# Two-layer relational graph convolution on one core: bias of layer 1 moved from TensorE to ScalarE's evictions

## The chip, the cores and the metric

The kernel runs on one core of a Trainium2 chip. The metric is the time of one execution in device microseconds (us). Three runs of the kernel before gave 3044.21 to 3046.74 us, median 3046.16.

## The reference

Nodes x [100000, 256], 25000 edges sorted by destination, 16 relations. Layernorm and relu come first, then two layers, and x is added at the end. Each layer is

```python
out = x @ root + bias                       # root [256, 256]
for r in range(16):                         # mean over the incoming edges of type r
    s   = segment_sum(x[src] * mask_r, dst)
    cnt = segment_sum(mask_r, dst)
    h   = s / maximum(cnt, 1)
    out = out + blockdiag(W[r]) applied to h   # 64 blocks of 4 x 4
```

with relu between the layers: `x = relu(layer(x, W1, root1, bias1)); x = layer(x, W2, root2, bias2)`. Most nodes have no edge, so for them only the dense part counts: relu(h @ root1 + bias1) @ root2 + bias2 + x.

## The kernel before

A setup block sorts out edge kinds and splits the weights: each root matrix into a high part rounded to fp32r and a low remainder (L469 to L472), each bias into bf16 parts that stand in several rows of bias1_parts, so that one bf16 matmul against a tile of ones adds the bias in fp32 quality.

Then one block with 197 steps works on two things at once. Step g handles group g of 512 nodes (the dense part, both layers), and a pair of tiles of 128 edges: steps 0 to 97 the edge part of layer 1 (the first loop), steps 98 to 195 that of layer 2 (the second loop). A third block corrects the rows of nodes that have edges.

Each engine has its own instruction queue, whose order is written out in a function step(g, r, layer) for each; engines wait for each other by counting semaphores. The steps are software-pipelined by hand: statistics and the normalized tile hn are made two groups ahead, the transposed tile one group ahead.

The dense part of a group in TensorE (PE): bias_one (L1017) opens both PSUM banks P1[0], P1[1] (one for each half of the 256 features of layer 1's output, 512 nodes wide) with a bias matmul each; layer_one (L1021) adds 6 matmuls to each, since hT and root1 both come as a high and a low part. It signals mm1_done once, after both banks. turn_nodes (L1008) transposes the next group. layer_two (L1033) multiplies with root2 in three parts, of which parts 0 and 1 read o1T_hi and part 2 reads o1T_lo. In layer 1, PE then transposes the edge tile he into P1[0] (L1111), and after ScalarE has copied that to hTe (L980) multiplies it with root1 into P1[1] (L1126). The next step's first PE work is expand (L1045).

ScalarE (ACT), in this order of its step: copy of psrc (L955, layer 1), sums (L939), the square roots for nodes (L902) and edges (L906, layer 1), save_o1 (L928: one relu eviction of both banks, 128x1024, to o1T_hi, rounded to fp32r), save_hT (L922, to hT_hi), node_norm (L908: hn, 4 instructions), and in layer 1 edge_norm (L915: he, 2) and hTe (L980); then scale_h (L941: h_scaled) and sums.

VectorE (DVE), in its order: product (L810: PSUM from expand times h_scaled), carry, bn_stats of nodes (L786) and of edges (L793, layer 1), reciprocals, o1_low_part (L843: o1T_lo = max(psum, 0) - o1T_hi), hT_low_part (L835), the second product, the residual addition (L876), carry, and masks (L827, same_dst).

GpSimd (POOL) adds up the messages (L715, L718) and issues the indirect DMAs: in layer 1 gathers of x and scatters of a table, in layer 2 reads of that table (L740) and gathers of layer 1's sums (L748), for which h_scaled waits. SP issues all other DMAs.

## Time and profile before

| what | value |
|---|---|
| median of three runs | 3046.16 us |
| the profiled execution's own time | 3044.13 us |
| its span, first to last instruction | 3042.4 us |
| PE busy | 2661.7 us (87%) |
| DVE busy | 2262.7 us (74%) |
| POOL busy | 2203.1 us (72%) |
| ACT busy | 1683.1 us (55%) |
| mean granted TensorE clock | 0.99 |

The span holds the setup (until about 140 us), the first loop (until about 1375), the second (until about 2475) and the third block. Shares of busy time are averages over all of these. PE is TensorE's matmuls, PEld its weight loads, which overlap them; the end of a matmul is modelled. An engine's idle time before an instruction is put down to what released it.

### The profile page before, as it was taken

The page shows a single profiled execution, that of the slowest core. Times are in us where ns is not written, and L with a number is a line of the kernel's source. Part 1 is how long each engine was busy: PE and PEld are TensorE (multiplying, and loading weights), DVE is VectorE, ACT ScalarE, POOL GpSimd, SP SyncE. Part 2 cuts the span into 40 slices and gives each one's busy share as a digit, 9 for nine tenths or more (in the row PEclk, how much of TensorE's full clock was granted, in tenths as well). Part 3 has the DMA queues.
Part 4 walks back from the last instruction along what each step waited for, and adds up shares of the span by engine and source line. Part 5 has one row for each costly group of instructions (what it writes and reads, how often), then busy time and mean ns, then how long its engine had stood idle before and what let it go on. Part 6 is the DMA issues. An engine that isn't in the chain of part 4 may idle for free. (4 is left out here: it accounts for less than half of the span.)

```text
span 3042.4 us, 68061 instructions
## 1 busy us (share of the span) xinstructions
PE 2661.7 (87%) x15844; PEld 2058.5 (68%) x16089; DVE 2262.7 (74%) x3605; ACT 1683.1 (55%) x3431; POOL 2203.1 (72%) x2209
## 2 busy tenths in 40 slices
PE   0199999999999999997999999989998968888886
PEld 0177777777777777775666666666666648888886
DVE  6677777777777777775888788878887856666665
ACT  0166666666666666664555555545555536666664
POOL 7366666666666666665888888888888868888886
PEclk9999999999999999998999999999999979999999
DMA  0344444444444444444666566655555545555553
GB/s 20 101 147 150 148 148 148 148 152 151 148 149 150 151 151 151 151 145 130 175 172 176 167 172 172 172 167 170 171 169 171 171 126 185 186 188 186 188 186 129
DMA packets 333159, 474.54 MB, mean 156 GB/s; under 512 B 72742, under 2 KB 263569, under 8 KB 332714
## 3 DMA queue, kind: packets, MB, share of 16 engines
q1 hardware_dynamic: 264114, 374.12, 37.0%
q0 software_dynamic: 68992, 99.82, 13.6%
q8 instruction: 21, 0.34, 0.1%
q14 instruction: 32, 0.26, 0.0%
HBM read 265.45 MB, written 209.94 MB: 156 GB/s over the span
## 5 line engine op out<-in xcount | busy, mean ns | idle before, releaser
L715 POOL TENSOR_TENSOR half<-prod 128x512 f32<-128x512 f32 x392 | 503.7, 1285 | 299.3 <-DVE prod L814 274.7
L814 DVE TENSOR_TENSOR prod<-banks,h_scaled 128x1024 f32<-128x1024 f32 x392 | 477.6, 1218 | 258.1 <-PE banks L1045 171.5
L912 ACT ACTIVATE hn<-x_sb,nnmr,nrstd 128x256 f32<-128x256 f32 x784 | 406.7, 598 | 0.8 <-DVE nnmr L801 0.8
L939 ACT ACTIVATE sums<-banks 128x256 f32<-128x256 f32 x392 | 148.7, 379 | 397.7 <-DVE msg L823 389.8
L718 POOL TENSOR_TENSOR msg<-half 128x256 f32<-128x256 f32 x392 | 287.6, 734 | 98.3 <-POOL half L715 95.1
L748 POOL DMA_INDIRECT h1in<-sum,idx_sum x196 | 305.7, 1560 | 54.4 <-issue 49.3
L1064 PE MATMUL banks<-msg,same_dst 128*128 128x256 f32 x784 | 255.3, 407 | 82.9 <-DVE same_dst L831 72.7
L846 DVE SCALAR_TENSOR_TENSOR o1T_lo<-banks,o1T_hi 128x1024 fp32r<-128x1024 f32 x196 | 240.0, 1224 | 96.5 <-ACT o1T_hi L931 96.5
L1025 PE MATMUL banks<-hT_hi,root_hi 128*128 128x512 f32 x784 | 284.0, 443 | 1.1 <-DVE hT_lo L838 1.1
L786 DVE BATCH_NORM_STATS2 nbn<-x_sb 128x6 f32<-128x512 f32 x392 | 259.9, 704 | 19.4 <-DMA x_sb<-in_x 13.5
L724 POOL DMA_INDIRECT xe<-in_x,ecol x196 | 192.0, 979 | 102.3 <-issue 61.5
L740 POOL DMA_INDIRECT idx_sum<-last_edge_of,ecol x196 | 193.1, 985 | 80.8 <-issue 63.5
L1037 PE MATMUL banks<-root_hi,o1T_hi 128*128 128x256 f32 x1568 | 246.4, 299 | 3.2 <-ACT o1T_hi L931 3.2
L1045 PE MATMUL banks<-w_parts,etab 64*128 64x512 bf16 x784 | 236.7, 382 | 12.2 <-issue 8.2
L1025 PE MATMUL banks<-hT_lo,root_hi 128*128 128x512 f32 x784 | 247.4, 396 | 0.0
L1025 PE MATMUL banks<-hT_hi,root_lo 128*128 128x512 f32 x784 | 247.1, 397 | 0.0
L1226 POOL DMA_INDIRECT xd<-in_x,idx_xd x196 | 206.5, 1054 | 53.2 <-issue 30.5
L876 DVE TENSOR_TENSOR x_sb<-banks,x_sb 128x1024 f32<-128x1024 f32 x196 | 237.9, 1214 | 5.7 <-PE banks L1037 4.4
L731 POOL DMA_INDIRECT last_edge_of<-ecol x196 | 198.5, 1013 | 59.5 <-issue 59.5
L838 DVE TENSOR_TENSOR hT_lo<-banks,hT_hi 128x1024 fp32r<-128x1024 f32 x196 | 237.9, 1214 | 0.4 <-ACT hT_hi L925 0.4
L1037 PEld LDWEIGHTS banks<-root_hi,o1T_hi 128*128 128x128 f32 x1568 | 208.5, 189 | 42.6 <-issue 28.6
L1064 PEld LDWEIGHTS banks<-msg,same_dst 128*128 128x128 f32 x784 | 118.4, 190 | 174.6 <-issue 174.2
(172 smaller groups left out, 6186.4 us busy)
## 6 DMA issues: line engine op xcount, KB each, us to landing
x_sb<-in_x SPq DMA_DIRECT2D x196, 512.0 KB
out<-x_sb SPq DMA_DIRECT2D x196, 512.0 KB
sum<-sums SPq DMA_DIRECT2D x196, 256.0 KB
p_src<-psrc_out SPq DMA_DIRECT2D x98, 256.0 KB
h1in<-p_src SPq DMA_DIRECT2D x98, 256.0 KB
s1d<-sum SPq DMA_DIRECT2D x98, 256.0 KB, 2.9
s2d<-sum SPq DMA_DIRECT2D x98, 256.0 KB
etab<-edge_table SPq DMA_DIRECT2D x196, 32.0 KB
```

Of the source, the lines that this page charges most:

```text
L715: G.tensor_tensor(half[:, :], prod[:, u, 0:2 * D], prod[:, u, 2 * D:4 * D], op=ALU.add).then_inc(half_ready, 1)
L718: G.tensor_tensor(msg[:, er % 2, u, :], half[:, 0:D], half[:, D:2 * D], op=ALU.add).then_inc(msg_ready, 1)
L748: pool.indirect_dma_start(out=h1in[:, er % 2, u, :], out_offset=None, in_=sum1, in_offset=at(idx_sum[:, er % 2, u:u + 1]), compute_op=ALU. ...
L786: last = V.bn_stats(nbn[:, q:q + 2, :].rearrange("p q s -> p (q s)"), x_sb[:, r % 4, q:q + 2, :].rearrange("p q d -> p d q"))
L814: V.tensor_tensor(prod[:, u, :].rearrange("p (i b o) -> p i b o", o=DB, i=DB), psum[3][:, :].rearrange("p (i b o) -> p i b o", o=DB, i=DB) ...
L838: V.tensor_tensor(hT_lo[:, :, :, :].rearrange("f k q p -> f q k p"), psum[0][:, :].rearrange("f (q k p) -> f q k p", q=Q, k=K), hT_hi[:, : ...
L846: V.scalar_tensor_tensor(out=o1T_lo[:, :, :, :].rearrange("f k q p -> f (k q p)"), in0=psum[1][:, :], scalar=0.0, in1=o1T_hi[:, :, :, :].b ...
L876: V.tensor_tensor(x_g, psum[2][:, :], x_g, op=ALU.add).then_inc(res_ready, 1)
L912: last = A(hn[:, q, :], x_sb[:, r % 4, q, :], ACT.Relu, scale=nrstd[:, q:q + 1], bias=nnmr[:, q:q + 1])
L1025: last = mm(P1[m][:, :], w[:, k, m * P:(m + 1) * P], h[:, k, :, :].rearrange("f q p -> f (q p)"), start=False, stop=(n == len(terms) - 1))
L1037: last = mm(OUT[q // 2][:, (q % 2) * D:(q % 2 + 1) * D], o1[:, k, q, :], w[:, k, :], start=False, stop=(part == 2 and k == K - 1), skip_gr ...
L1064: mm(XT[u][:, 0:D], same_dst[:, er % 2, u, :], msg[:, er % 2, u, :], start=True, stop=True).then_inc(agg_done, 1)
```

## The change

Layer 1's bias is no longer added by matmuls. ScalarE adds it while it evicts, one PSUM bank (one half of the features) at a time, since the bias of each half is another column; a second ScalarE instruction per half takes the bias off the rounded high part, into a new tile o1_less, and VectorE forms the low part of each half as max(psum, -bias) - (hi - bias). PE's layer_one signals each bank by itself, and counts of the semaphores mm1_done, o1_hi_ready and o1_lo_ready double. The bias matmul for the edge part (L1121) stays. The diff, cut to its core:

```diff
--- before.py
+++ after.py
@@ -75,6 +75,7 @@
         root1_sb = sb("root1_sb", [P, K, D])
         root2_sb = sb("root2_sb", [P, K, D])
         bias1_col = sb("bias1_col", [P, K])
+        minus_bias1 = sb("minus_bias1", [P, K])
         bias1_parts = sb("bias1_parts", [P, 2 * D], BF16)
         bias2_parts = sb("bias2_parts", [P, 2 * D], BF16)
 
@@ -466,6 +467,7 @@
                     settle()
                     dve.sem_inc(kinds_ready, 1)
                     dve.wait_ge(consts_in, 15 * 16)
+                    do(V.tensor_scalar(minus_bias1[:, :], bias1_col[:, :], -1.0, None, ALU.mult))
                     for whole, hi, lo in ((root1_sb, root1_hi, root1_lo), (root2_sb, root2_hi, root2_lo)):
                         do(V.tensor_copy(hi[:, :, :], whole[:, :, :]))
                         settle()
@@ -557,6 +559,8 @@
         same_dst = sb("same_dst", [P, 2, 2, P])
         prod = sb("prod", [P, 2, W])
         half = sb("half", [P, W // 2])
+        o1_less = sb("o1_less", [P, K, Q * P])
+        o1_less_ready = sem("o1_less_ready")
         msg = sb("msg", [P, 2, 2, D])
         sums = sb("sums", [P, 2, 2, D])
 
@@ -834,17 +838,17 @@
 
                 def hT_low_part(n):
 
-                    waits(dve, "dve", (hT_hi_ready, n + 1), (mm1_done, n))
+                    waits(dve, "dve", (hT_hi_ready, n + 1), (mm1_done, 2 * n))
                     V.tensor_tensor(hT_lo[:, :, :, :].rearrange("f k q p -> f q k p"),
                                     psum[0][:, :].rearrange("f (q k p) -> f q k p", q=Q, k=K),
                                     hT_hi[:, :, :, :].bitcast(F32).rearrange("f k q p -> f q k p"),
                                     op=ALU.subtract).then_inc(hT_ready, 1)
 
-                def o1_low_part(g):
-
-                    waits(dve, "dve", (o1_hi_ready, g + 1), (mm2_done, g))
-                    V.scalar_tensor_tensor(out=o1T_lo[:, :, :, :].rearrange("f k q p -> f (k q p)"), in0=psum[1][:, :], scalar=0.0,
-                                           in1=o1T_hi[:, :, :, :].bitcast(F32).rearrange("f k q p -> f (k q p)"),
+                def o1_low_part(g, m):
+
+                    waits(dve, "dve", (o1_less_ready, 2 * g + m + 1), (mm2_done, g))
+                    V.scalar_tensor_tensor(out=o1T_lo[:, m, :, :].rearrange("f q p -> f (q p)"), in0=P1[m][:, :],
+                                           scalar=minus_bias1[:, m:m + 1], in1=o1_less[:, m, :],
                                            op0=ALU.max, op1=ALU.subtract).then_inc(o1_lo_ready, 1)
 
                 def step(g, r, layer):
@@ -864,7 +868,8 @@
                     if layer == 1 and next_pair(g, 1):
                         edge_root(e + 1)
                     if has_nodes(g):
-                        o1_low_part(g)
+                        o1_low_part(g, 0)
+                        o1_low_part(g, 1)
                     if not known(g) or g + 1 < GROUPS:
                         hT_low_part(g + 1)
                     if has_pair(g):
@@ -921,14 +926,18 @@
 
                 def save_hT(n):
 
-                    waits(act, "act", (xT_done, n + 1), (mm1_done, n))
+                    waits(act, "act", (xT_done, n + 1), (mm1_done, 2 * n))
                     A(hT_hi[:, :, :, :].rearrange("f k q p -> f q k p"),
                       psum[0][:, :].rearrange("f (q k p) -> f q k p", q=Q, k=K), ACT.Copy).then_inc(hT_hi_ready, 1)
 
-                def save_o1(g):
-
-                    waits(act, "act", (mm1_done, g + 1), (mm2_done, g), (o1_lo_ready, g))
-                    A(o1T_hi[:, :, :, :].rearrange("f k q p -> f (k q p)"), psum[1][:, :], ACT.Relu).then_inc(o1_hi_ready, 1)
+                def save_o1(g, m):
+
+                    waits(act, "act", (mm1_done, 2 * g + m + 1), (mm2_done, g), (o1_lo_ready, 2 * g))
+                    A(o1T_hi[:, m, :, :].rearrange("f q p -> f (q p)"), P1[m][:, :], ACT.Relu,
+                      bias=bias1_col[:, m:m + 1]).then_inc(o1_hi_ready, 1)
+                    waits(act, "act", (o1_hi_ready, 2 * g + m + 1))
+                    A(o1_less[:, m, :], o1T_hi[:, m, :, :].bitcast(F32).rearrange("f q p -> f (q p)"), ACT.Identity,
+                      bias=minus_bias1[:, m:m + 1]).then_inc(o1_less_ready, 1)
 
                 def save_sums(e, er, u, layer):
 
@@ -967,7 +976,8 @@
                     if layer == 1 and next_pair(g, 1):
                         edge_std(e + 1)
                     if has_nodes(g):
-                        save_o1(g)
+                        save_o1(g, 0)
+                        save_o1(g, 1)
                     if not known(g) or g + 1 < GROUPS:
                         save_hT(g + 1)
                     if not known(g) or g + 2 < GROUPS:
@@ -1014,17 +1024,13 @@
                             last = T(XT[q // 2][:, at:at + P], hn[:, q, k * P:(k + 1) * P], ident[:, :])
                     last.then_inc(xT_done, 1)
 
-                def bias_one():
-                    for m in range(K):
-                        mm(P1[m][:, :], bias1_parts[:, m * P:(m + 1) * P], ones[:, :], start=True, stop=False)
-
                 def layer_one():
                     terms = [(k, w, h) for w, h in ((root1_hi, hT_hi), (root1_lo, hT_hi), (root1_hi, hT_lo)) for k in range(K)]
                     for m in range(K):
                         for n, (k, w, h) in enumerate(terms):
                             last = mm(P1[m][:, :], w[:, k, m * P:(m + 1) * P], h[:, k, :, :].rearrange("f q p -> f (q p)"),
-                                      start=False, stop=(n == len(terms) - 1))
-                    last.then_inc(mm1_done, 1)
+                                      start=(n == 0), stop=(n == len(terms) - 1))
+                        last.then_inc(mm1_done, 1)
 
                 def bias_two():
                     for a in range(2):
@@ -1071,16 +1077,14 @@
                         expand(e, er, 0, layer)
                     if layer == 2 and has_nodes(g):
 
-                        waits(pe, "pe", (o1_lo_ready, g), (hTe_ready, PAIRS), (psrc_ready, PAIRS))
-                        bias_one()
+                        waits(pe, "pe", (o1_lo_ready, 2 * g), (hTe_ready, PAIRS), (psrc_ready, PAIRS))
                     if at_end:
                         aggregate(PAIRS - 2, PAIRS - 2, 1, 1)
                     elif second_sums(g):
                         aggregate(e - 2, er - 2, 1, layer)
                     if layer == 1:
 
-                        waits(pe, "pe", (o1_lo_ready, g), (hTe_ready, e), (psrc_ready, e))
-                        bias_one()
+                        waits(pe, "pe", (o1_lo_ready, 2 * g), (hTe_ready, e), (psrc_ready, e))
                     if has_nodes(g):
 
                         waits(pe, "pe", (hT_ready, g + 1))
@@ -1096,10 +1100,10 @@
 
                         waits(pe, "pe", (res_ready, g))
                         bias_two()
-                        waits(pe, "pe", (o1_hi_ready, g + 1))
+                        waits(pe, "pe", (o1_hi_ready, 2 * g + 2))
                         layer_two(0)
                         layer_two(1)
-                        waits(pe, "pe", (o1_lo_ready, g + 1))
+                        waits(pe, "pe", (o1_lo_ready, 2 * g + 2))
                         layer_two(2).then_inc(mm2_done, 1)
 
                     waits(pe, "pe", (hT_ready, g + 2 if not known(g) or g + 1 < GROUPS else GROUPS))
```

## Rows read from the trace of the kernel before

**Rows 1.** Windows: us; busy us (count) of PE, PEld, DVE, ACT, POOL; clock; DMA; GB/s

```profile
90.00:1325.00 1235.00, 1168.81 (x6500) 872.95 (x6594) 952.90 (x1542) 772.14 (x1518) 764.64 (x761) 1.00 0.45 148
1400.00:2400.00 1000.00, 903.24 (x5070) 655.52 (x5161) 808.32 (x1179) 515.70 (x998) 828.57 (x726) 0.99 0.60 169
2480.00:2500.00 20.00, 5.39 (x24) 5.05 (x25) 5.73 (x10) 3.26 (x7) 11.55 (x17) 0.50 0.51 164
2600.00:2700.00 100.00, 85.64 (x673) 81.49 (x681) 62.53 (x128) 60.67 (x145) 82.86 (x111) 1.00 0.58 185
```

**Rows 2.** Line L980: count, min/median/max ns, first and last start

```profile
L980 ACT ACTIVATE hTe<-banks x98: 597/598/599, 154.7 to 1372.0; 128x512 f32<-128x512 f32 x98
```

**Rows 3.** Timeline, one step of the first loop: start, us, engine, line, instruction, count

```profile
1011.66 1.22 DVE L814 TENSOR_TENSOR prod<-banks,h_scaled 128x1024 f32<-128x1024 f32 x1 [1.66 <-PE banks L1045]
...
1011.94 0.59 PE L1019 MATMUL banks<-ones,bias_parts 128*128 128x512 bf16 x2
...
1012.18 0.82 PE L1025 MATMUL banks<-hT_hi,root_hi 128*128 128x512 f32 x2
...
1015.73 1.02 ACT L931 ACTIVATE o1T_hi<-banks 128x1024 fp32r<-128x1024 f32 x1
...
1019.52 1.09 ACT L919 ACTIVATE he<-xe,enmr,erstd 128x256 f32<-128x256 f32 x2
...
1019.98 0.60 PE L1111 MATMUL banks<-ident,he 128*128 128x128 f32 x4
...
1020.73 0.60 ACT L980 ACTIVATE hTe<-banks 128x512 f32<-128x512 f32 x1
...
1021.47 1.97 PE L1126 MATMUL banks<-root_sb,hTe 128*128 128x256 f32 x8
...
1023.37 0.60 PE L1045 MATMUL banks<-w_parts,etab 64*128 64x512 bf16 x2
```

**Rows 4.** Timeline, steps of the second loop (DVE's first product, then one step)

```profile
1477.48 1.22 DVE L814 TENSOR_TENSOR prod<-banks,h_scaled 128x1024 f32<-128x1024 f32 x1 [0.45 <-ACT h_scaled L949]
...
1904.17 0.67 PE L1064 MATMUL banks<-msg,same_dst 128*128 128x256 f32 x2 [0.80 <-DVE same_dst L831]
...
1904.74 1.23 DVE L814 TENSOR_TENSOR prod<-banks,h_scaled 128x1024 f32<-128x1024 f32 x1 [0.67 <-ACT h_scaled L949]
...
1908.25 1.01 ACT L931 ACTIVATE o1T_hi<-banks 128x1024 fp32r<-128x1024 f32 x1
...
1909.16 1.02 ACT L925 ACTIVATE hT_hi<-banks 128x1024 fp32r<-128x1024 f32 x1
...
1909.43 1.23 DVE L846 SCALAR_TENSOR_TENSOR o1T_lo<-banks,o1T_hi 128x1024 fp32r<-128x1024 f32 x1 [0.42 <-ACT o1T_hi L931]
...
1910.58 1.22 DVE L838 TENSOR_TENSOR hT_lo<-banks,hT_hi 128x1024 fp32r<-128x1024 f32 x1
...
1914.36 0.59 DVE L831 TENSOR_SCALAR same_dst<-banks,ecol 128x128 f32<-128x128 f32 x2
...
1915.92 1.22 DVE L814 TENSOR_TENSOR prod<-banks,h_scaled 128x1024 f32<-128x1024 f32 x1 [0.97 <-ACT h_scaled L949]
```

**Rows 5.** Groups by shape, ACT and DVE: busy us, mean ns, idle before

```profile
L912 ACT ACTIVATE hn<-x_sb,nnmr,nrstd 128x256 f32<-128x256 f32 x784 | 406.7, 598 | 0.8 <-DVE nnmr L801 0.8
...
L949 ACT ACTIVATE h_scaled<-he,ecol 128x256 f32<-128x256 f32 x196 | 87.8, 498 | 0.1
...
L1341 ACT ACTIVATE o1T_hi<-banks,bias_col 128x256 fp32r<-128x256 f32 x196 | 81.5, 467 | 2.2 <-PE banks L1367 2.2
...
L902 ACT ACT_TABLE_LOAD x1 | 1.3, 1283 | 134.5 <-DVE nbn L786 134.5
...
L1296 DVE TENSOR_TENSOR o1T_lo<-o1T,o1T_hi 128x512 fp32r<-128x512 f32 x98 | 68.1, 695 | 54.3 <-ACT o1T L1341 53.8 <-issue 0.5
```

**Rows 6.** Timeline of ACT in the setup steps

```profile
144.21 1.08 ACT L919 ACTIVATE he<-xe,enmr,erstd 128x256 f32<-128x256 f32 x2
145.44 0.91 ACT L949 ACTIVATE h_scaled<-he,ecol 128x256 f32<-128x256 f32 x2
```

## The prediction

> **What bounds it now.** I read busy time by stage first, then one step of each loop in the timeline. The kernel has a loop over 98 steps with the edge part of layer 1, a loop over 98 steps with the edge part of layer 2, and a third loop that the change leaves alone. The first has TensorE busy for 1169 of 1235 us; in the second no engine is full: PE 903, POOL 829, DVE 808 of 1000 us [rows 1]. Busy shares don't decide here, since each step is a ring of waits. So I look for the ring that closes last in each loop.
>
> *First loop.* The eviction L980, once a step, runs from 154.7 to 1372.0 in 98 instances, so the period is 1217.3/97 = 12.55 us [rows 2]. One step of the timeline shows the ring [rows 3]: PE's expansion L1045, DVE's product L814 (which waits for it), the statistics of DVE behind it, then ACT in the order of its queue: the root of the variance, o1T_hi at 1015.73, hT_hi, hn, he (1019.52 to 1020.61), hTe at 1020.73, PE's L1126 at 1021.47 and the next expansion at 1023.37. PE looks full, but this ring through ACT has nearly no room: hTe starts 0.15 after PE's transpose L1111 ends (1020.58), and had ACT been the limit, it would have started 0.10 before the end of he, at 1020.51. ACT has thus **0.22 us of room per step**. (ACT instructions that follow each other overlap by 0.10: o1T_hi at 1908.25 lasts 1.01 and hT_hi starts at 1909.16 [rows 4].)
>
> *Second loop.* From 1477.48 to 1915.92 the first product of the step runs 41 times, 40 periods of 10.96 us [rows 4]. DVE's own chain, from that product at 1904.74 through the node statistics, ACT's o1T_hi, o1T_lo, hT_lo, the second product, the residual and the masks (end 1914.95), takes 10.21; then DVE sits idle 0.97 until h_scaled comes, which waits for a gather that POOL issued. POOL's queue, which holds the gathers, seems to set the period (829 us busy of 1000, without the gaps between its DMA issues), and DVE has **about 0.75 us of room** on average (10.96 less 10.21).
>
> **The change, part by part.**
>
> *Removed: the bias matmuls L1019*, two per step. In the first loop they start at 1011.94; the L1025 matmuls behind them end 0.82 after 1012.18, and as a pair of these takes 0.63 when it isn't held up, they were held until 1012.37. So they cost PE 0.43 per step, 42 us over 97 periods, if PE is what the step waits for. But they stand behind the expansion L1045 and beside the ring through DVE and ACT, not in it: once that ring has no room, their time becomes idle time of PE. In the second loop they fall into PE's wait for the masks (0.80 idle before L1064 [rows 4]): worth nothing before and after. PE's waits stay where they were.
>
> *Added: ACT's section.* Instead of one eviction (start to hT_hi's start: 0.91), ACT runs hi(0), less(0), hi(1), less(1), and each less waits for the end of the hi ahead of it. Nothing of this can start early. PE finishes the first half some 1.4 us before the second, but save_o1 stands in ACT's queue behind the two root instructions, which wait for DVE's statistics, and both halves are done when it gets there. Durations:
> - hi: the third loop evicts 128x256 with this same bias column in 0.467 [rows 5]. 256 more columns cost half of what 512 cost between hTe (0.60) and o1T_hi (1.02), 0.21: **0.68**. Lower bound 0.60, the half eviction without bias [rows 2]; upper bound 0.71, as for less.
> - less: no row has Identity. It reads SBUF and takes one column as operand; h_scaled does so too, 0.498 for 256 columns [rows 5], so 0.21 more: **0.71**. Lower bound 0.60; upper bound that of hn with two such operands, 0.598 + 0.21 = 0.81.
> - the wait of ACT for itself: in the setup he ends at 145.29 and h_scaled, which reads it, starts at 145.44: **0.15** [rows 6]; upper bound 0.17, the step from ACT's o1T_hi to DVE's o1T_lo [rows 4].
>
> From the start of the section: hi(0) 0 to 0.68, less(0) 0.83 to 1.54, hi(1) 1.44 to 2.12, less(1) 2.27 to 2.98, hT_hi from 2.88. **The section grows from 0.91 to 2.88, by 1.97 us.**
>
> The Trainium skill ("ScalarE: Activation LUTs", What ACT_TABLE_LOAD costs) gives 280 ns plus 0.833 ns per column for an ACTIVATE whose bias is a pointer. By that both kinds would take 0.71, the section 2.93, and the time would be an estimated 9 us above my sum.
>
> *Moved: DVE's low part*, in two halves. A half costs about 0.70 (L1296, 128x512 [rows 5]). Half 0 (from 1.71) is hidden behind ACT; half 1 runs 3.15 to 3.85, beside hT_hi (2.88 to 3.90), so it is hidden too. hT_lo starts 0.17 after hT_hi, at 4.07; it started 2.33 after the section's start (1910.58 against 1908.25). **DVE's chain grows by 1.74.** Were the halves not hidden, they would add 0.2. The column minus_bias1 is one tiny DVE operation in the setup: nothing.
>
> *Behind ACT's section* stand hT_hi, hn, he, hTe, h_scaled and sums; behind DVE's stand hT_lo, the second product, the residual, carry and masks. In the first loop the hTe route takes the delay: 1.97 less 0.22 of room is 1.75 a step, a period of 14.30. The next latest there is PE: layer_two waits for the hi halves, which are complete 2.12 after the section's start where o1T_hi took 1.02, so L1111, now 4.25 after that start, moves to 5.35, or to 5.4 for hT_lo (4.07 + 1.22 and a wait). It ends 0.6 later, and hTe could start at 6.15 by PE but only at 4.78 + 1.97 = 6.75 by ACT. The order holds by 0.6 us. **97 x 1.75 = 170 us.**
>
> In the second loop DVE's chain becomes 10.21 + 1.74 = 11.95, above POOL's 10.96: 0.99 a step, **97 x 0.99 = 96 us**. POOL then idles, and the gathers land before they are wanted.
>
> **Sum.** 170 + 96 = 266. The profiled execution took 3044.1 (span 3042.4, 1.7 around it), 2.0 under the median of 3046.2. So 3044.1 + 266 + 2.0, rounded up for the setup and the steps at the borders: **3313 us**, 8.8% slower.
>
> **Rivals.**
>
> *A. ACT's section is hidden, and PE gives back its 0.43* (the other side: faster). It needs the section to fit into ACT's room of 0.22 in the first loop. For it: ACT is busy only 772 of 1235 us and PE 95% [rows 1]. Against it: the 0.12 us between he and hTe shows that ACT's free time lies elsewhere, in front of the statistics. It decides at a growth of 0.22 us; above that, each 0.01 costs 1 us. Time: 3046 - 42 = 3004. Chance 0.03.
>
> *B. Only the first loop grows.* POOL, or the landing of its gather, holds the second loop if DVE's chain has more slack than I read, for instance if hT_lo were late now for another reason. Against it: hT_lo follows o1T_lo without a gap now. Time: 3046 + 170 = 3216. Chance 0.05.
>
> *C. Identity needs another function table.* At least two loads of 1.283 us [rows 5] in each of 196 steps, on ACT's path: 503 more, 3816. For it: nothing in this kernel uses Identity. Against it: Sqrt, Relu and Copy alternate under one load in the whole run. Chance 0.02. The Trainium skill (same page, Table sets) says that cheap functions, identity among them, stand in every set; by that this rival is out, and no row here shows it.
>
> *D. The clock falls.* PE's work would spread over 14.3 us instead of 12.55. Between 2480 and 2500 us, with PE mostly waiting (5.4 us of work), the granted clock was 0.50, the level of 1.2 GHz; in the third loop, with 14% of PE's time in gaps, it stayed at 1.00, 2.4 GHz [rows 1], and the gaps that I expect are as short as those. At the lower level, L1126 alone would take 1.9 us more on the ring of the first loop: 97 x 1.9 = 184, so about 3497. Chance 0.02. The Trainium skill ("TensorE: Matmul & The Clock Gate", Part 1) lets the clock follow how busy PE has been; it is this rule that the rival rests on.
>
> Remaining 0.02: something not in the profile, slower by an amount that I can't price.
>
> **Numbers.** The forecast (both loops grow) has 0.86. Its bounds: with 0.60 for all four instructions, hT_hi starts at 2.50, 0.38 less on each of 194 periods, 74 us less, 3239; with 0.71 and 0.81 and waits of 0.17, it starts at 3.18, 0.30 more, 58 us, 3371. I take 3235 to 3375; the rivals lie outside with 0.14 in all. Differences under 0.2% (6 us) can't be told from none. Faster 0.03 (A), same 0.01, slower 0.96.
>
> **What would show it.** First loop: L980 period near 14.3, he followed by hTe with no gap, PE idle ahead of L1126 or L1111, PE's clock still near 1.00. Second loop: no idle time of DVE before the first product, period near 12.0, POOL waiting for products. Both: hi 0.68, less 0.71, 0.15 between hi and less. It would be wrong if hTe still followed PE's L1111 in the first loop, if DVE still waited for h_scaled in the second, or if table loads appear.

## The result, and the profile after

The changed kernel takes 3311.1 us (3308.1 to 3312.7), the kernel before 3045.5 beside it: a ratio of 1.087, 95% interval 1.085 to 1.089. The forecast was 3313. Its profiled execution has a span of 3311.0 us and took 3312.7, the longest of the four; that of the kernel before took 3044.1, less than each of its four runs (3044.2 to 3046.7).

By windows, the first and the second loop of the kernel after (columns as in [rows 1]):

```profile
160.00:1500.00 1340.00, 1185.71 (x6264) 841.53 (x6357) 954.17 (x1590) 910.32 (x1775) 748.74 (x749) 1.00 0.41 132
1570.00:2700.00 1130.00, 932.75 (x5061) 694.52 (x5153) 861.04 (x1312) 706.89 (x1314) 860.79 (x755) 0.97 0.56 156
```

PE is now 88% busy in the first loop where it was 95%, and 83% in the second where it was 90%. All engines got more idle except ACT, which got the work: 68% against 63%, and 63% against 52%. The granted clock fell in the second loop, from 0.99 to 0.97; the forecast had placed that risk in the first loop only.

The line that stands for the period of the first loop (columns as in [rows 2]):

```profile
L990 ACT ACTIVATE hTe<-banks x98: 569/575/598, 157.9 to 1545.4; 128x512 f32<-128x512 f32 x98
```

(1545.4 - 157.9)/97 = 14.304 us, against 12.549 before. For the second loop I take the gather into h1in, which also runs through all its pairs: from 1568.8 to 2726.2, 11.93 us a period, against 1394.9 to 2461.0, 10.99, before. So 170.2 us come from the first loop and 91.3 from the second. The remaining 7 of the 268.6 us of span lie at the borders: the first hTe comes 3.2 later, the stretch between the loops is 0.5 longer, and 3.4 more follow the last gather, behind which the last steps of the second loop are still to run.

One step of the first loop after, in the timeline (compare [rows 3]):

```profile
1010.26 0.69 ACT L936 ACTIVATE o1T_hi<-banks,bias_col 128x512 fp32r<-128x512 f32 x1
...
1011.07 0.72 ACT L939 ACTIVATE o_less<-o1T_hi,minus_bias 128x512 f32<-128x512 f32 x1
...
1011.69 0.67 ACT L936 ACTIVATE o1T_hi<-banks,bias_col 128x512 fp32r<-128x512 f32 x1
...
1012.48 0.73 ACT L939 ACTIVATE o_less<-o1T_hi,minus_bias 128x512 f32<-128x512 f32 x1
1012.50 1.19 PE L1043 MATMUL banks<-root_hi,o1T_hi 128*128 128x256 f32 x8 [1.10 <-ACT o1T_hi L936]
...
1013.11 1.01 ACT L930 ACTIVATE hT_hi<-banks 128x1024 fp32r<-128x1024 f32 x1
...
1014.29 1.23 DVE L842 TENSOR_TENSOR hT_lo<-banks,hT_hi 128x1024 fp32r<-128x1024 f32 x1
...
1015.81 0.63 PE L1115 MATMUL banks<-ident,he 128*128 128x128 f32 x4 [0.20 <-issue]
1015.99 1.08 ACT L924 ACTIVATE he<-xe,enmr,erstd 128x256 f32<-128x256 f32 x2
...
1016.97 0.57 ACT L990 ACTIVATE hTe<-banks 128x512 f32<-128x512 f32 x1
...
1017.69 1.97 PE L1130 MATMUL banks<-root_sb,hTe 128*128 128x256 f32 x8 [0.21 <-ACT hTe L990]
```

The reader is to see two things. ACT's section, from the first hi (L936) at 1010.26 to hT_hi at 1013.11, takes 2.85 us where it took 0.91. And the link that comes last ahead of hTe is another one now: he ends at 1017.07 and hTe starts at 1016.97, overlapped as ACT's instructions are here when they wait for nothing else. Before, hTe followed PE's transpose by 0.15; now the transpose starts at 1015.81 and is long done. PE waits twice in this step: 1.10 us for the hi halves, and 0.21 for hTe ahead of its last eight matmuls.

One step of the second loop after, in the timeline (compare [rows 4]):

```profile
2019.85 1.20 DVE L818 TENSOR_TENSOR prod<-banks,h_scaled 128x1024 f32<-128x1024 f32 x1
...
2020.02 0.67 PE L1070 MATMUL banks<-msg,same_dst 128*128 128x256 f32 x2 [1.27 <-DVE same_dst L835]
...
2023.40 0.69 ACT L936 ACTIVATE o1T_hi<-banks,bias_col 128x512 fp32r<-128x512 f32 x1
...
2025.62 0.73 ACT L939 ACTIVATE o_less<-o1T_hi,minus_bias 128x512 f32<-128x512 f32 x1
...
2026.25 1.00 ACT L930 ACTIVATE hT_hi<-banks 128x1024 fp32r<-128x1024 f32 x1
2026.52 0.75 DVE L850 SCALAR_TENSOR_TENSOR o1T_lo<-banks,minus_bias,o_less 128x512 fp32r<-128x512 f32 x1 [0.67 <-ACT o_less L939]
...
2027.49 1.22 DVE L842 TENSOR_TENSOR hT_lo<-banks,hT_hi 128x1024 fp32r<-128x1024 f32 x1 [0.22 <-ACT hT_hi L930]
...
2031.29 0.59 DVE L835 TENSOR_SCALAR same_dst<-banks,ecol 128x128 f32<-128x128 f32 x2
...
2031.80 1.20 DVE L818 TENSOR_TENSOR prod<-banks,h_scaled 128x1024 f32<-128x1024 f32 x1
```

DVE's first product starts at 2019.85 and again at 2031.80, both times right behind the masks (2031.29 and 0.59 more). The 0.97 us of idle time ahead of it is gone: DVE's chain sets this loop, and PE waits 1.27 for the masks where it waited 0.80. From the section's start (2023.40) to hT_lo it is 4.09 us in this step and 4.03 in that of the first loop (1010.26 to 1014.29), before 2.33.

POOL, whose queue the prediction took for what holds the second loop of the kernel before, shows the same change. Its waits from 1700 to 2300 us, the kernel before and the kernel after (us in total, times, longest; one row of each):

```profile
POOL half L715 <- POOL msg L718: 9.0, 54, 0.2
POOL half L719 <- DVE prod L818: 51.4, 44, 1.5
```

Before, POOL never waited for a product there, and its few other waits are for its own instructions, for the issue of a DMA or 0.3 us at most for PE: its queue set the period of 10.99. Afterwards it waited for DVE's product 44 times.

Groups by shape of the kernel after, ACT and DVE (columns as in [rows 5]):

```profile
L939 ACT ACTIVATE o_less<-o1T_hi,minus_bias 128x512 f32<-128x512 f32 x392 | 283.8, 724 | 46.8 <-ACT o1T_hi L936 0.4
L936 ACT ACTIVATE o1T_hi<-banks,bias_col 128x512 fp32r<-128x512 f32 x392 | 265.5, 677 | 2.2 <-PE banks L1031 1.6
...
L907 ACT ACT_TABLE_LOAD x1 | 1.3, 1283 | 135.3 <-DVE nbn L790 135.3
...
L850 DVE SCALAR_TENSOR_TENSOR o1T_lo<-banks,minus_bias,o_less 128x512 fp32r<-128x512 f32 x392 | 294.4, 751 | 332.4 <-ACT o_less L939 332.4
```

hi takes 0.677 us, less 0.724, DVE's half 0.751, and Identity caused no table load: the one load of the run is that of the first square root.

### The profile page after: what moved, and what is told of

The parts are those of the page before. It is cut to its first block and busy times, and to the rows that moved or that the text cites. A ratio compares the mean times of both kernels' runs of the same rounds, so it can differ in the third digit from the quotient of the medians.

```text
span 3311.0 us, 69284 instructions
## 1 busy us (share of the span) xinstructions
PE 2692.0 (81%) x15453; PEld 2054.2 (62%) x15697; DVE 2326.3 (70%) x3802; ACT 2021.6 (61%) x4019; POOL 2202.4 (67%) x2209
## 5 line engine op out<-in xcount | busy, mean ns | idle before, releaser
L850 DVE SCALAR_TENSOR_TENSOR o1T_lo<-banks,minus_bias,o_less 128x512 fp32r<-128x512 f32 x392 | 294.4, 751 | 332.4 <-ACT o_less L939 332.4
L1070 PE MATMUL banks<-msg,same_dst 128*128 128x256 f32 x784 | 269.0, 426 | 169.5 <-DVE same_dst L835 122.1
L1043 PE MATMUL banks<-root_hi,o1T_hi 128*128 128x256 f32 x1568 | 237.0, 293 | 113.6 <-ACT o1T_hi L936 113.4
L1043 PEld LDWEIGHTS banks<-root_hi,o1T_hi 128*128 128x128 f32 x1568 | 201.1, 189 | 198.1 <-issue 194.9
L939 ACT ACTIVATE o_less<-o1T_hi,minus_bias 128x512 f32<-128x512 f32 x392 | 283.8, 724 | 46.8 <-ACT o1T_hi L936 0.4
L1031 PE MATMUL banks<-hT_hi,root_hi 128*128 128x512 f32 x784 | 287.4, 449 | 5.8 <-DVE hT_lo L842 2.4
L1070 PEld LDWEIGHTS banks<-msg,same_dst 128*128 128x128 f32 x784 | 120.8, 194 | 272.8 <-issue 271.8
L936 ACT ACTIVATE o1T_hi<-banks,bias_col 128x512 fp32r<-128x512 f32 x392 | 265.5, 677 | 2.2 <-PE banks L1031 1.6
L1031 PE MATMUL banks<-hT_hi,root_lo 128*128 128x512 f32 x784 | 258.4, 412 | 0.0
L1031 PE MATMUL banks<-hT_lo,root_hi 128*128 128x512 f32 x784 | 253.2, 405 | 0.0
```

Source lines behind the costliest of these rows:

```text
L850: V.scalar_tensor_tensor(out=o1T_lo[:, m, :, :].rearrange("f q p -> f (q p)"), in0=P1[m][:, :], scalar=minus_bias1[:, m:m + 1], in1=o1_les ...
L936: A(o1T_hi[:, m, :, :].rearrange("f q p -> f (q p)"), P1[m][:, :], ACT.Relu, bias=bias1_col[:, m:m + 1]).then_inc(o1_hi_ready, 1)
L939: A(o1_less[:, m, :], o1T_hi[:, m, :, :].bitcast(F32).rearrange("f q p -> f (q p)"), ACT.Identity, bias=minus_bias1[:, m:m + 1]).then_inc( ...
L1031: last = mm(P1[m][:, :], w[:, k, m * P:(m + 1) * P], h[:, k, :, :].rearrange("f q p -> f (q p)"), start=(n == 0), stop=(n == len(terms) - 1))
L1043: last = mm(OUT[q // 2][:, (q % 2) * D:(q % 2 + 1) * D], o1[:, k, q, :], w[:, k, :], start=False, stop=(part == 2 and k == K - 1), skip_gr ...
L1070: mm(XT[u][:, 0:D], same_dst[:, er % 2, u, :], msg[:, er % 2, u, :], start=True, stop=True).then_inc(agg_done, 1)
```

## The experiments

Times are medians beside runs of the kernel before on the same chip; "period" is that of the first or the second loop, read from the line of hTe and that of the gather into h1in. Before: 12.55 and 10.99. Changed kernel: 14.30 and 11.93. The row of e6_early has three of its four executions (3124.1, 3155.6, 3169.2), and its ratio is of their mean; the fourth took 3177.4, and its profile is the one from which the two periods are read.

| run | time, us | ratio to before (95% interval) | first period | second period |
|---|---|---|---|---|
| e1_no_bias | 3035.3 | 0.997 (0.996 to 0.998) | 12.43 | 11.00 |
| e3_bias_back | 3310.3 | 1.088 (1.086 to 1.089) | 14.31 | 11.90 |
| e4_spare | 3155.8 | 1.037 (1.035 to 1.039) | 13.37 | 11.27 |
| e2_order | 3275.7 | 1.076 (1.075 to 1.078) | 13.84 | 12.02 |
| e5_order_bias | 3229.4 | 1.060 (1.058 to 1.061) | 13.84 | 11.52 |
| e6_early | 3155.6 | 1.033 (1.028 to 1.039) | 12.89 | 11.98 |
| e8_early_bias | 3097.1 | 1.017 (1.015 to 1.018) | 12.99 | 11.05 |
| e7_folded | 3027.2 | 0.993 (0.992 to 0.994) | 12.34 | 11.00 |
| e9_fewer_waits | 3007.9 | 0.987 (0.986 to 0.989) | 12.12 | 10.99 |

### The removal alone, and the removal undone

e1_no_bias, the kernel before without the bias matmuls of the dense part:

```diff
-                                      start=False, stop=(n == len(terms) - 1))
+                                      start=(n == 0), stop=(n == len(terms) - 1))
...
-                        bias_one()
...
-                        bias_one()
```

> The kernel before without the bias matmuls of the dense part of layer 1, and nothing else (the output lacks bias1 there). Theory (rings): the first loop has 0.22 us of room in its ring through ACT, so its period falls from 12.55 only to 12.33 although PE loses 0.43 us of work; the second loop keeps its period, as the matmuls lay in a wait. 97 x 0.22 = 21 us less, about 3024. Rival (PE's work is what counts in the first loop): 97 x 0.43 = 42 us less, about 3004. Rival (they never cost anything): no change.

It took 3035.3, 9 us less: half of what I expected. The rival with the full 42 us is out, and so is the one without any change, since the interval ends at 0.998. Line hTe of this kernel (columns as in [rows 2]):

```profile
L980 ACT ACTIVATE hTe<-banks x98: 597/597/598, 155.3 to 1360.8; 128x512 f32<-128x512 f32 x98
```

Its timeline, one step of the first loop:

```profile
1016.35 0.70 PE L1064 MATMUL banks<-msg,same_dst 128*128 128x256 f32 x2
...
1017.05 0.30 PEld L1025 LDWEIGHTS banks<-hT_hi,root_hi 128*128 128x128 f32 x2 [0.41 <-issue]
...
1017.63 0.63 PE L1025 MATMUL banks<-hT_hi,root_lo 128*128 128x512 f32 x2
...
1020.73 1.01 ACT L931 ACTIVATE o1T_hi<-banks 128x1024 fp32r<-128x1024 f32 x1
...
1021.86 1.02 PEld L1037 LDWEIGHTS banks<-root_hi,o1T_hi 128*128 128x128 f32 x8 [0.28 <-issue]
```

The same place in the kernel before:

```profile
1011.35 0.70 PE L1064 MATMUL banks<-msg,same_dst 128*128 128x256 f32 x2
...
1012.84 0.62 PE L1025 MATMUL banks<-hT_hi,root_lo 128*128 128x512 f32 x2
```

Two things show. In e1_no_bias, behind L1064 at 1016.35, the queue of weight loads stands idle for 0.41 on issue ahead of layer_one: two groups of waits lie between the two in PE's queue, and the bias matmuls had covered part of that time. From L1064 to the second pair of L1025 matmuls it is 1.28 us, where the kernel before has 1.49, so the removal saves PE 0.21 and not 0.43. And of the 0.21 only 0.12 reached the period. The weight loads of layer_two now stand idle 0.28 us before 1021.86; the row puts that down to issue, but the first of them starts 0.12 behind the end of o1T_hi (1021.74), as an instruction does that waited for it. I read that as a second ring, ACT's o1T_hi to layer_two to the transpose to hTe, which I had not looked at. That its room was 0.12 us is worked out from the period; no run moves this link alone.

e3_bias_back, the changed kernel with the two matmuls back at their place, as work that layer_one then starts over:

```diff
+                def bias_one():
+                    for m in range(K):
+                        mm(P1[m][:, :], bias1_parts[:, m * P:(m + 1) * P], ones[:, :], start=True, stop=True)
...
                         waits(pe, "pe", (o1_lo_ready, 2 * g), (hTe_ready, e), (psrc_ready, e))
+                        bias_one()
```

> The changed kernel with the two bias matmuls per step put back at their old place as dead work (layer_one starts its accumulation anew over them). Theory: PE has idle time there in both loops, no change, 3311 within 6. Rival (the removal did give back its 0.43 us in the first loop and the rest was larger than I worked out): 42 us more, 3353.

3310.3: no change. Once ACT's ring holds the first loop, the two matmuls are free, in both directions. Rival A's gain did not exist in the changed kernel.

### Work put onto ACT's section, without the change

e4_spare, the kernel before with two spare copies between o1T_hi and hT_hi:

```diff
                         save_o1(g)
+                        for n in range(2):
+                            A(spare[:, n, :], root1_sb[:, :, :].rearrange("p k d -> p (k d)"), ACT.Copy)
```

> The kernel before with two spare ACT copies of 128x512 from SBUF between o1T_hi and hT_hi, about 1.01 us in a row. Theory: first loop 1.01 less 0.22 of room = 0.79 a step, 77 us; second loop: hT_hi 1.01 later, hT_lo 0.78 later, room about 0.75, so 0 to 10 us; together about 3127. Rival (ACT is idle 40% of the time, its work is hidden): no change, 3046. Rival (every us on ACT costs a us in both loops): 196 more, 3242.

3155.8, 111 us more where I expected 81. In the timeline of a step of the second loop:

```profile
2004.31 1.02 ACT L932 ACTIVATE o1T_hi<-banks 128x1024 fp32r<-128x1024 f32 x1 [0.21 <-PE banks L1028]
...
2005.23 1.14 ACT L973 ACTIVATE spare<-root_sb 128x512 f32<-128x512 f32 x2
...
2006.27 1.02 ACT L926 ACTIVATE hT_hi<-banks 128x1024 fp32r<-128x1024 f32 x1
...
2007.47 1.22 DVE L839 TENSOR_TENSOR hT_lo<-banks,hT_hi 128x1024 fp32r<-128x1024 f32 x1 [0.73 <-ACT hT_hi L926]
```

L973 are the two copies. They lengthen the section by 1.04 us (1.14 for both, and 0.10 of overlap). The first loop's period rose by 0.82: 1.04 less the 0.22 of room that the prediction read. The second rose by 0.28, not by 0.1 at most. The first line says why: o1T_hi waited 0.21 for PE's layer_one. When DVE has no idle time left, the masks release PE's aggregation and layer_one, and the eviction of both banks at once has to wait for the last matmul. The sum bears that out: DVE's chain of 10.21, plus 0.83 by which hT_lo comes later (3.16 behind o1T_hi where it was 2.33), plus 0.21, is 11.25, and the period is 11.27. So the kernel before had nearer 0.5 us of room here than 0.75. Both rivals are out.

### Another order of the same four instructions

e2_order:

```diff
                         save_o1(g, 0)
                         save_o1(g, 1)
+                        less_o1(g, 0)
+                        less_o1(g, 1)
```

(save_o1 keeps only hi; less_o1 is the less instruction with its wait.)

> The changed kernel with ACT's four instructions in another order: hi(0), hi(1), less(0), less(1), so that neither less has to wait for its hi. Theory (ACT's section is on both rings): the section shortens from 2.85 to 2.40 us, first-loop period 14.30 to 13.85, second loop 0.45 less as well, 194 x 0.45 = 87 us less, about 3224. Rival (first loop held by PE, which waits 1.1 us for both hi halves): both are complete 0.85 earlier, so the first loop falls by 0.85 to 13.45 and the whole by 82 or more from that loop alone. Rival (the self-waits are free): no change, 3311.

3275.7: 35 us less, not 87. The first loop did as worked out, 13.84; the rival that PE's wait for the hi halves holds it is out, since that would have given 13.45. The second loop didn't fall at all: 12.02, where it had been 11.93. By windows, three microseconds of one step, and the loop (columns as in [rows 1]):

```profile
1999.00:2002.00 3.00, 3.00 (x9) 2.38 (x8) 2.23 (x4) 0.58 (x2) 2.70 (x2) 0.56 0.51 140
1570.00:2700.00 1130.00, 977.29 (x5147) 732.32 (x5146) 848.07 (x1304) 685.39 (x1303) 852.62 (x749) 0.93 0.55 154
```

The timeline of that step, ACT:

```profile
2003.51 0.69 ACT L936 ACTIVATE o1T_hi<-banks,bias_col 128x512 fp32r<-128x512 f32 x1 [0.70 <-PE banks L1035]
```

The loop's granted clock is 0.93. In the three microseconds behind PE's wait for the masks it is 0.56, near the level of 1.2 GHz. layer_one is then slow, and hi(1), which now comes 0.85 us earlier, waits 0.70 for the second bank. The next run tests that.

e5_order_bias is e2_order with the dead bias matmuls of e3_bias_back in the wait for the masks.

> The reordered kernel (e2_order) with the two dead bias matmuls put into PE's wait for the masks. In e2_order the first loop fell to 13.84 as worked out, but the second stayed at 12.02 instead of 11.5: PE waits 1.3 to 1.4 us for the masks, in two of three steps its granted clock then drops to 0.5 for a while, layer_one takes longer and hi(1) waits 0.7 for it. Theory (clock): work in that wait keeps the clock up in most steps, the second loop falls to about 11.5, 50 us less: about 3225. Rival (hi(1) waits for PE's second half at any clock): no change, 3275.

3229.4, second loop 11.52. Adding dead work to PE made the kernel 46 us faster. The loop's window:

```profile
1570.00:2700.00 1130.00, 975.60 (x5383) 717.62 (x5478) 867.99 (x1342) 696.09 (x1342) 875.66 (x778) 0.97 0.58 161
```

The clock is 0.97 over that window and 0.99 from 1700 to 2300, against 0.92 in e2_order there. The clock records of the two traces say the same by steps. Of 93 steps of the second loop (all but its first few and last), 50 have a fall to the half level in e2_order, which is half and not two of three, and 8 in e5_order_bias. From one first product to the next it is 11.4 to 11.5 us in steps of e2_order without a fall, and 12.4 to 12.7 in those with one. Against e3_bias_back, which has the same dead matmuls, the reordering alone is worth 0.47 a step in the first loop and 0.38 in the second, where 0.45 was worked out for both; in e2_order the clock took the second part.

### The same instructions at another place

e6_early:

```diff
+                    if has_nodes(g):
+                        save_o1(g, 0)
                     if not known(g) or g + 2 < GROUPS:
                         node_std(g + 2)
...
                     if has_nodes(g):
-                        save_o1(g, 0)
                         save_o1(g, 1)
```

> The changed kernel with half 0 (hi and less) moved ahead of the two roots in ACT's queue, into the time in which ACT waits for DVE's statistics; same instructions, same count. Theory (only what lies between the roots and hT_hi counts): the section shrinks from 2.85 to about 1.47, first-loop period 14.30 to 12.92 (36 us above before), second loop back to 10.99 to 11.3: total 3080 to 3115. Rival (ACT's and DVE's added work counts wherever it stands): 3311 as before.

3124 to 3177, a wide spread, and all of it above the 3080 to 3115 that I expected. The first loop fell to 12.89: the same work, with half of it moved ahead of two instructions, costs 0.34 a step instead of 1.76. The second stayed at 11.98 in the execution that was profiled, in two kinds of steps: of some 60 in the middle of the loop, 28 take 10.9 to 11.1, the best that was worked out, and 32 take 12.0 to 13.8. By the clock records 49 of 93 steps have a fall, and those without one take 11.4 at most. ACT in the timeline of a longer one:

```profile
2008.07 0.69 ACT L936 ACTIVATE o1T_hi<-banks,bias_col 128x512 fp32r<-128x512 f32 x1 [1.37 <-PE banks L1032]
...
2008.88 0.72 ACT L939 ACTIVATE o_less<-o1T_hi,minus_bias 128x512 f32<-128x512 f32 x1
...
2009.51 0.28 ACT L907 ACTIVATE nstd<-nbn,eps_col 128x4 f32<-128x4 f32 x1
```

hi(0) waits 1.37 us for the first bank, and the square root, on which DVE's next step hangs, waits behind it in the queue. e8_early_bias is e6_early with the dead bias matmuls of e3_bias_back:

> e6_early with the dead bias matmuls in PE's wait for the masks. In e6_early the first loop took 12.89 as worked out, but the second 11.98: steps at full clock take 10.93, steps in which the granted clock is 0.5 behind that wait take 12.3 to 13.8, as hi(0) waits for PE's first half. Theory (clock): with work in the wait most steps stay at full clock, second loop 11.0 to 11.15, total 3083 to 3100. Rival (the slow steps come from the order on ACT itself): no change, 3162.

3097.1, second loop 11.05, and no step of those 93 has a fall of the clock. In the first loop, where the clock had never fallen, the same dead matmuls cost 0.10 a step (12.99 against 12.89). With half 0 ahead and the wait filled, the same ACT and DVE instructions as in the change (338 us more busy time on ACT there, 64 on DVE) cost 50 us in place of 266.

### A version that beats both

e7_folded has neither the bias matmuls nor the less pass. DVE's low part is max(psum, -bias) - hi, which lacks bias1; its product with root2_hi, bias1 @ root2_hi, is made once in the setup and added with bias2. Half 0 goes ahead of the roots.

```diff
-                    waits(dve, "dve", (o1_less_ready, 2 * g + m + 1), (mm2_done, g))
+                    waits(dve, "dve", (o1_hi_ready, 2 * g + m + 1), (mm2_done, g))
...
-                                           scalar=minus_bias1[:, m:m + 1], in1=o1_less[:, m, :],
+                                           scalar=minus_bias1[:, m:m + 1],
+                                           in1=o1T_hi[:, m, :, :].bitcast(F32).rearrange("f q p -> f (q p)"),
...
-                        mm(OUT[a][:, :], ones[:, 0:P], bias2_parts[:, :], start=True, stop=False, skip_group_check=True)
+                        mm(OUT[a][:, :], ones[:, 0:P], bias12_parts[:, :], start=True, stop=False, skip_group_check=True)
```

> A version meant to beat both: no less pass and no bias matmul in layer 1. hi = relu(psum + bias) per half by ACT, half 0 ahead of the roots; DVE forms max(psum, -bias) - hi, which lacks bias1, and the missing bias1 @ root2_hi is a constant row that is made once in the setup and added with bias2. Theory: first loop held by PE's own ring, 12.55 - 0.43 = 12.12, 42 us less; second loop at POOL's 10.99; some 4 us more in the setup: about 3008. Rival (another ring closes at once, as in e1_no_bias, where only 0.12 of 0.43 came back): 3030 to 3040. Rival (TensorE's clock drops in the longer wait for the masks): above 3040.

3027.2, faster than before by 0.7%, but by half of what I expected: first period 12.34, again 0.21 less. This time the whole 0.21 reached the period, so I looked for the missing 0.22 in PE's own queue. The rival of the clock (above 3040) is out: the clock fell in one step of 93. PE's weight loads at that place:

```profile
1022.80 0.30 PEld L1099 LDWEIGHTS banks<-msg,same_dst 128*128 128x128 f32 x2 [0.42 <-issue]
1023.46 0.30 PEld L1060 LDWEIGHTS banks<-hT_hi,root_hi 128*128 128x128 f32 x2 [0.36 <-issue]
```

e9_fewer_waits takes out of e7_folded the waits ahead of layer_one that an earlier wait of PE already covers:

```diff
-                        waits(pe, "pe", (o1_lo_ready, 2 * g), (hTe_ready, e), (psrc_ready, e))
+                        waits(pe, "pe", (psrc_ready, e))
...
-                        waits(pe, "pe", (hT_ready, g + 1))
+                        if known(g) and g == 0:
+                            waits(pe, "pe", (hT_ready, g + 1))
```

> e7_folded without the waits ahead of layer_one that an earlier wait of PE already covers (of two groups with four semaphores one wait is left in layer 1, none in layer 2). In e7_folded taking the bias matmuls out gave 0.21 of the 0.43 us expected in the first loop; PE's weight load behind it then stands 0.41 idle on issue. Theory (PE's queue needs that time for its waits, and the bias matmuls had covered it): idle falls to about 0.2, first loop from 12.34 to 12.13 to 12.2, 14 to 20 us less: 3007 to 3014. Rival (that idle time is something else, such as the stop of the matmul before): no change, 3027.

3007.9, the fastest of all: 1.3% under the kernel before. The rival that the idle time is something else (no change) is out. The same weight loads:

```profile
1020.04 0.30 PEld L1099 LDWEIGHTS banks<-msg,same_dst 128*128 128x128 f32 x2 [0.42 <-issue]
1020.49 0.30 PEld L1060 LDWEIGHTS banks<-hT_hi,root_hi 128*128 128x128 f32 x2
```

The 0.36 to 0.41 of idle time is gone, from one weight load's start to the other it is 0.45 where it was 0.66, and the first period is 12.12. That is the 12.55 - 0.43 of the prediction, and it took one more edit than the one for which it had been worked out.

## Why the prediction came out

**What held.** *The rings.* ACT's section closes the first loop and DVE's chain the second. Their growth was 1.94 for the section (forecast 1.97) and 1.70 to 1.76 for DVE's chain (1.74), the periods 14.30 and 11.93 (14.30 and 11.95). e4_spare shows the first ring without the change, and the first loops of e2_order and e6_early that it is the place of the work and not its amount that costs. POOL's queue as the limit of the second loop before stood in the prediction as what "seems"; the waits shown above bear it out, and its period stayed at 10.99 to 11.00 in e1_no_bias, e7_folded and e9_fewer_waits.

*The prices.* hi 0.677 (forecast 0.68, from the quarter as wide eviction with the same bias plus the slope between two others), less 0.724 (0.71), ACT's wait for itself 0.12 (0.15). The small errors cancel in part. The Trainium skill ("ScalarE: Activation LUTs", What ACT_TABLE_LOAD costs) would have put both at 0.71; the rows show one below and one above it. The Trainium skill (same page and section) also states that ACTIVATEs back to back overlap by about 93 ns, which is seen here as 0.10.

*Free work.* The removed matmuls gave nothing back in the changed kernel (e3_bias_back), DVE's halves were hidden, and the table of functions was loaded once. The Trainium skill ("ScalarE: Activation LUTs", Table sets) lists identity among the cheap functions that stand in every set, and the trace agrees: one load of 1.283 us in the whole run.

**What did not.**

1. *The price of the removed matmuls.* The term of 0.43 us a step was mis-sized: the removal alone frees 0.21 of PE's time, since two groups of waits in PE's queue come into the open. It entered only rival A, whose 3004 should have been about 3026 (3046 less 97 x 0.21); the forecast stood on its being worth nothing.
2. *Rooms.* I took the room of the first loop from the link he to hTe, the right one for work put behind o1T_hi, but read it from one step: 0.22. Over steps 15 to 94 of the kernel before, the time between the end of he and hTe is 0.08 on average, so the room is 0.18, and 1.94 less 0.18 is the 1.76 by which the period grew. The forecast had 1.97 less 0.22: two small errors that cancel. The next latest link there, PE's transpose, was to be 0.6 us earlier than ACT and is 0.4, as L1115 starts 5.55 behind the section's start and not 5.4. For the removal the link o1T_hi to layer_two counts, with some 0.12. In the second loop I took 0.75 from DVE's chain, and e4_spare shows about 0.5, because of layer_one. The changed kernel was spared that: its first half needs only the first bank, and its second half is evicted 1.43 us later (2023.40 and 2024.83).
3. *The clock.* Rival D was placed in the first loop, where the clock stayed at 1.00 with PE's waits of 1.1 us. It came in the second. Windows of the kernel after (columns as in [rows 1]):

```profile
2008.00:2011.00 3.00, 3.00 (x8) 2.39 (x9) 2.62 (x4) 0.38 (x1) 2.47 (x3) 0.53 0.55 183
2011.00:2020.00 9.00, 7.59 (x48) 5.69 (x48) 6.43 (x12) 7.14 (x13) 6.43 (x7) 1.00 0.57 143
```

PE in its timeline at that point:

```profile
2007.82 1.19 PE L1070 MATMUL banks<-msg,same_dst 128*128 128x256 f32 x2 [1.44 <-DVE same_dst L835]
2008.45 1.42 PE L1031 MATMUL banks<-hT_hi,root_hi 128*128 128x512 f32 x2
```

PE had waited 1.44 us; the two L1070 matmuls took 1.19 us together where in an undisturbed step they take 0.67, L1031 was as slow, and the clock came back within the step. Here it cost little. The clock fell in 21 of the 93 steps, and in 8 in e3_bias_back, where PE's wait is filled and the second period is 11.90 against 11.93, 3 us in all. In e2_order and e6_early the same thing took 46 and 58 us. The Trainium skill ("TensorE: Matmul & The Clock Gate", Part 1) reports for three measured kernels that the events of the clock gate hold the half and the full rate alone; the clock records of these runs agree, with 1.00 and 0.50 and nothing else.
4. *Borders.* I allowed 1 us, the rounding up, for the first and last steps; they took 7. That made up for the 5 us by which the two periods fell short of the sum: the spans differ by 268.6 where the forecast had 267.
5. *The spread.* I took the profiled execution of the kernel before to be 2.0 us under the median, and carried that over. That of the kernel after came out 1.6 over its median. So the medians differ by 265.6, the spans by 268.6. That 3311 lies 2 us from 3313 is in part luck: each of these terms is of that size, with either sign.

## What to carry to other kernels

Price an added instruction by its place in a queue: look which instruction behind it closes the loop's ring and how much room that link has, not how busy the engine is. The same four instructions cost 266 us behind the square roots, and with half of them ahead 108, or 50 once PE's clock was kept up. Removed work is worth only what the next ring, and the waits that it had covered, leave of it, so look also for waits that earlier ones already cover.

## What the runs showed of the hardware that I had not expected

A pair of dead matmuls in a wait of TensorE made a kernel faster, by 46 us in e5_order_bias against e2_order and by 58 us in e8_early_bias against e6_early. What they kept up was the granted clock, which falls to the half level for a few microseconds about when PE's wait for the masks ends. Such waits, by kernel, and the steps with a fall among 93 of the second loop:

| run | PE's wait for the masks, median, us | steps with a fall |
|---|---|---|
| before | 0.81 | 0 |
| e3_bias_back | 0.83 | 8 |
| e8_early_bias | 0.90 | 0 |
| e5_order_bias | 0.90 | 8 |
| e7_folded, e9_fewer_waits | 1.30 | 1 each |
| e1_no_bias | 1.30 | 4 |
| e6_early | 1.35 | 49 |
| after | 1.36 | 21 |
| e2_order | 1.44 | 50 |

Filling the wait cut the falls in all three pairs (21 to 8, 50 to 8, 49 to 0). But the length of the wait alone doesn't decide. Two rows of e7_folded, its longest wait for the masks (1.3 us, 54 times) and its clock from 1700 to 2300:

```profile
PE banks L1099 <- DVE same_dst L864: 70.4, 54, 1.3
```

```profile
1700.00:2300.00 600.00, 510.59 (x2941) 388.35 (x2996) 504.20 (x765) 323.93 (x654) 497.01 (x437) 1.00 0.62 171
```

A wait hardly shorter than in the kernel after leaves the clock at 1.00 here. What else counts stays open. A fall also costs only where something waits for PE behind it: hi(1) in e2_order and hi(0) in e6_early, and next to nothing in the kernel after.

And two groups of waits in TensorE's queue leave its weight loads idle for 0.36 to 0.41 us, which shows only once the matmuls between them are gone. With the redundant waits out, 0.21 us a step came back.
